# Neighbourhood attention and routed experts: keys and key masks one fp16 element further right in SBUF

### What does this kernel compute?

```python
qkv = xh @ w_qkv.T + b_qkv
qkv = qkv.reshape(B, H, W, 3, NH, d).transpose(3, 0, 4, 1, 2, 5)
q = qkv[0] * scale
k = qkv[1]
v = qkv[2]
...
ri = sh[:, None] + jnp.arange(K)[None, :]
ci = sw[:, None] + jnp.arange(K)[None, :]
kw = k[:, :, ri[:, :, None, None], ci[None, None, :, :], :]
vw = v[:, :, ri[:, :, None, None], ci[None, None, :, :], :]
attn = jnp.einsum('bnhwd,bnhiwjd->bnhwij', q, kw)
...
attn = attn + bias[None]
a = jax.nn.softmax(attn.reshape(B, NH, H, W, K * K), axis=-1)
a = a.reshape(B, NH, H, W, K, K)
out = jnp.einsum('bnhwij,bnhiwjd->bnhwd', a, vw)
```

### What was edited?

`k1` and `k2` get rows of KR * W + 2 elements in place of KR * W (KR is 14, W is 56), and the keys and the mask are written, and read by the score matmuls, from element 1 on.

```diff
+KO, KW = 1, KR * W + 2
...
-        "k1": sb("k1", [128, 2, HP, KR * W], F16),
-        "k2": sb("k2", [96, 2, HP, KR * W], F16),
+        "k1": sb("k1", [128, 2, HP, KW], F16),
+        "k2": sb("k2", [96, 2, HP, KW], F16),
...
-            queue.dma_start(ht["k1"][row:row + 32, s, :, :], k_part(src, s, r0, h)).then_inc(done, 16)
+            queue.dma_start(ht["k1"][row:row + 32, s, :, KO:KO + KR * W], k_part(src, s, r0, h)).then_inc(done, 16)
...
-    queue.dma_start(ht["k2"][32 * h:32 * h + 32, s, :, :], k_part(qk_hi, s, r0, h)).then_inc(done, 16)
+    queue.dma_start(ht["k2"][32 * h:32 * h + 32, s, :, KO:KO + KR * W], k_part(qk_hi, s, r0, h)).then_inc(done, 16)
...
-    queue.dma_start(ht["k2"][64:96, s], k_mask[cls].rearrange("p (a n) -> p a n", a=1).to_broadcast([32, HP, KR * W])
+    queue.dma_start(ht["k2"][64:96, s, :, KO:KO + KR * W], k_mask[cls].rearrange("p (a n) -> p a n", a=1).to_broadcast([32, HP, KR * W])
...
-                                           k[0:rows, s, hp, :].rearrange("p (r w) -> p r w", w=W
+                                           k[0:rows, s, hp, KO:KO + KR * W].rearrange("p (r w) -> p r w", w=W
                                                                          )[:, :, key_col(t):key_col(t) + KCOL],
```

### What did one profiled run look like?

How to read it: one execution, slowest core, us unless ns; L and a number is a source line. 1 busy time by engine, 2 the same in 40 slices (tenths; PEclk the granted TensorE clock), 3 DMA queues, 4 the chain that set the end, 5 groups by cost and what they waited for, 6 DMA issues and landing times. The chain is left out here.

```text
span 1131.1 us, 36473 instructions
## 1 busy us (share of the span) xinstructions
PE 1055.8 (93%) x11665; PEld 923.4 (82%) x11665; DVE 732.6 (65%) x2676; ACT 751.0 (66%) x1776; POOL 725.4 (64%) x782
## 2 busy tenths in 40 slices
PE   4899889999999987998799999999999999999995
PEld 2566669999999986887588888888888888888984
DVE  7888878999999985888777544444444444443442
ACT  3566669999999984656767556556556556556862
POOL 6423236766676761677778878666667666666565
PEclk9999989999999998998899999999999999999998
DMA  6888989879787846898777444443343444453522
GB/s 173 230 251 257 288 238 238 217 199 228 194 225 198 228 110 197 293 291 283 253 225 162 70 74 67 58 56 48 55 59 45 55 60 49 88 97 50 125 26 33
DMA packets 189817, 172.22 MB, mean 152 GB/s; under 512 B 74991, under 2 KB 170263, under 8 KB 189283
## 3 DMA queue, kind: packets, MB, share of 16 engines
q1 hardware_dynamic: 148594, 127.79, 42.8%
q0 software_dynamic: 21984, 31.18, 15.3%
q10 hardware_dynamic: 19104, 11.52, 4.5%
HBM read 94.61 MB, written 63.58 MB: 140 GB/s over the span
## 5 line engine op out<-in xcount | busy, mean ns | idle before, releaser
L1560 ACT ACTIVATE c_xn<-ce_ps,keep_b 128x256 f16<-128x256 f32 x392 | 202.0, 515 | 210.7 <-PE ce_ps L1402 206.0
L1891 DVE TENSOR_TENSOR c_x<-c_xt,c_xn 128x256 f16<-128x256 f32 x424 | 181.8, 432 | 155.5 <-ACT c_xt L1560 135.0
L1416 PE MATMUL ce_ps<-w2s,c_xn 128*128 x1696 | 282.1, 272 | 0.0
L1416 PE MATMUL ce_ps<-w2s,c_x 128*128 x848 | 231.1, 272 | 0.0
L993 POOL TENSOR_TENSOR b_p<-b_s,b_p 128x392 f16<-128x392 f32 x196 | 178.8, 933 | 79.3 <-DVE b_p L877 73.6
L1402 PE MATMUL ce_ps<-o_a_attn,w1s 128*128 128x256 f16 x1968 | 222.2, 273 | 1.9 <-DVE c_x L1891 1.8
L1402 PEld LDWEIGHTS ce_ps<-o_a_attn,w1s 128*128 x1968 | 186.1, 98 | 31.2 <-issue 2.8
L1560 ACT ACTIVATE c_xt<-ce_ps,keep_b 128x256 f32<-128x256 f32 x392 | 204.4, 521 | 0.0
L1416 PEld LDWEIGHTS ce_ps<-w2s,c_xn 128*128 128x128 f16 x1696 | 164.1, 98 | 22.3 <-issue 0.4
L1604 POOL DMA_INDIRECT out<-c_xs,o_a_attn x90 | 150.4, 1671 | 49.0 <-issue 19.9
L938 ACT ACTIVATE b_s<-h_o_hi,b_neg_max 128x196 f32<-128x196 f32 x392 | 167.3, 483 | 0.3 <-DVE b_neg_max L858 0.3
(11 more groups left out here) (195 smaller groups left out, 1729.4 us busy)
## 6 DMA issues: line engine op xcount, KB each, us to landing
h_v<-v_rows SPq DMA_DIRECT2D x98, 199.1 KB
a_w_in<-in_w SPq DMA_DIRECT2D x16, 512.0 KB, 4.5
c_w_in<-in_w SPq DMA_DIRECT2D x16, 512.0 KB, 5.2
v_rows<-h_v_sb SPq DMA_DIRECT2D x14, 455.0 KB, 7.0
a_x<-in_x SPq DMA_DIRECT2D x14, 448.0 KB, 6.1
qk_hi<-h_o_hi SPq DMA_DIRECT2D x14, 448.0 KB, 4.9
qk_lo<-h_o_lo SPq DMA_DIRECT2D x14, 448.0 KB, 5.7
attn<-o_a_attn ACTq DMA_DIRECT2D x192, 32.0 KB, 3.3
```

The source lines that it names most:

```text
L1416: mm = pe.matmul(ps_y[:, s, h * C:(h + 1) * C], g[:, s, hc, h * 128:(h + 1) * 128], w2s[:, bass.ds(experts[h], 1), w, a:a + C].rearrange(" ...
L1560: last = act.activation(dst, ps_h[:, hc % 4, 0:ST], ACT.Gelu, bias=b1_sb[:, bass.ds(e * HC + hc, 1)], scale=1.0 / WSCALE)
L1891: dve.tensor_tensor(g_lo[:, s, hc, :], gf[:, hc % 4, :], g_hi[:, s, hc, :], ALU.subtract).then_inc(gs_ok, 1)
```

### What were the times without the change?

| | before |
|---|---|
| time, median of 3 | 1135.17 us (1134.72 to 1136.75) |
| profiled execution | 1132.93 us, span 1131.1 us |
| TensorE busy (PE) | 1055.8 us, 93% of the span |
| VectorE (DVE) | 732.6 us, 65% |
| ScalarE (ACT) | 751.0 us, 66% |
| GpSimd (POOL) | 725.4 us, 64% |
| score matmuls, first and last start | 162.5 and 413.6 us |

### Did it help?

The kernel needs nearly the same time, 0.37% more.

| | before | after |
|---|---|---|
| median of 22 runs | 1135.28 us (1130.83 to 1139.14) | 1138.66 us (1135.91 to 1142.94) |
| ratio to before | | 1.0037, 95% interval 1.0026 to 1.0049 |
| span of the profiled execution | 1131.1 us | 1137.2 us |
| score matmuls, first and last start | 162.5 and 413.6 us | 162.5 and 418.5 us |

By the ratio the kernel became slower by 0.37%, about 4.2 us (the two medians differ by 3.4 us). The profiled attention stage begins at the same time and is 4.9 us longer.

The account below looks back on a forecast made before the run. VectorE was taken to bound the attention stage, so TensorE's 5.9 us saving would become waiting, with an estimated 0.5 us off from pipeline filling and moments where TensorE is behind: 1134.6 us, between 1131.0 and 1137.0.

Parts of the forecast that it names:

- the loads land in 4.2 us and would have to take two or three times as long to cost anything: Attention stage key loads: asked for more than half of a half-band (14 steps, 18 us) ahead, so no waiting was expected.
- slower keys: Keys written at a two-byte offset land later; 1 us of waiting in each of 14 half-bands gives 1149 us; slower 0.13.
- VectorE sets the steady pace: Attention stage: VectorE needs 1.285 us a step, 252 us for 196 steps, so what TensorE saves becomes waiting.
- the odd start costs 0.07 us for four score matmuls: Score matmuls of L783: windows at an odd element take 0.43 us, not 0.36; 84 steps fewer, 5.9 us less TensorE work.

Follow-up runs that it names:

- the 2-byte writes alone: Changed kernel's writes and longer rows, score matmuls reading from addresses of the old parity, against the kernel before: 1139.02 us, ratio 1.0038.
- the four other kernels without 2-byte writes: Against before: only other columns read, 0.9984; keys and masks 4 bytes further right, 1.0011; 32 bytes, 1.0001; changed row length, writes from element 0, 0.9982.

### Why was the prediction wrong?

The prediction was no change (1134.6 us, at most 1137.0), since VectorE sets the pace of the attention stage and late keys have time to spare. The change made the kernel 0.37% slower (1.0037, interval 1.0026 to 1.0049; 1138.66 us). The cause is the DMA writes of keys and masks: one fp16 element further right they start 2 bytes past a 4-byte boundary, and a packet of 1568 bytes takes 118 ns in place of 99. With those writes and windows that begin at elements of the old parity, the kernel took 1.0038 of before (1.0021 to 1.0056); with rows of the same length and, in six of seven tiles, the very windows of the changed kernel, but writes at multiples of 4 bytes, 0.9982 (0.9966 to 0.9998). These two kernels differ in one number of the source, the element at which the rows begin. It moves the reads along; the faster of the two is the one that reads as the changed kernel does.

- **Step that failed: the loads land in 4.2 us and would have to take two or three times as long to cost anything.** The prediction named slower keys as the way to a slower kernel. It set them aside because the loads of a half-band (14 steps of scores, 18 us) are asked for more than half of one ahead, and a landing takes 4.2 us; and it reckoned the cost in every half-band alike. The 4.2 us are the median of one group of loads over the whole kernel, and they grew to 4.8 us only. At the beginning of the attention stage the queues ask for the values of image 0, for keys, queries and mask of image 1, and for the constants of the stage behind, all at once, and from 160 to 190 us the DMA engines were full (share 1.04 before). There the last load of the second half-band, its mask, was asked for 9.2 us before its first step and took 8.0 us, not 4.2: 1.2 us were spare. After the change it took 10.6 us, a third more, and TensorE stood for 2.96 us (2.6 us with the 2-byte writes alone, 0.47 us with writes 32 bytes further right). In the first 10 us of the stage the full engines moved 188 GB/s in place of 216 (190 with the 2-byte writes alone, 212 to 226 in the kernels without them). They delay whatever they carry: queries asked for at the same time landed in 8.8 us in place of 7.2, and TensorE stopped four more times, for 0.59 to 1.81 us, each time 1.25 to 1.6 us after a packet on the queue of instructions. In all it stood for 6.9 us in the first 60 us, against 1.8 us before and 2.7 to 3.7 us in the four other kernels without 2-byte writes. From step 55 of 196 on, with the DMA engines at 0.87 of their time, the dearer packets cost nothing that shows: the changed kernel stays 4.8 us behind until the last step.
- **Step that held: VectorE sets the steady pace.** From cast to cast two steps took 2.57 us before and after, and 140 steps passed without a gain. The test is a weak one, as the next point shows: TensorE had only about 0.06 us per 14 steps to give.
- **Step that failed without effect on the sum: the odd start costs 0.07 us for four score matmuls.** Five of seven tiles went to an even start, and their blocks went from 0.43 to 0.40 us, not to 0.36; the two others went to 0.43. A half-band of 14 steps has 10 x 0.43 + 4 x 0.37 = 5.8 us of score blocks before and 10 x 0.40 + 4 x 0.43 = 5.7 after. So TensorE was saved about 0.06 x 14 = 0.8 us in the stage, and not the 5.9 us of the prediction. With a shift of two elements, all starts of the same parity as before, tile 6 went from 0.37 to 0.42 us: parity is not what sorts them. The section on the hardware says what does.

The risk could be read in the trace of before: at the beginning of the stage the DMA engines are full and the last load of the second half-band lands 1.2 us before it is used. How much it would cost could not be read there, as no row of it has the price of a write at 2 bytes past a 4-byte boundary; the prediction gave it none.

### What carries over to other kernels?

Before an SBUF buffer is shifted for a reader's sake, look at who writes it: packets of 1568 bytes written 2 bytes off a 4-byte boundary took 19% longer here, and an even number of elements, in the shift and in the length of a row, keeps the write at a multiple of 4 bytes (3 ns dearer, not 19). Price a dearer transfer by the busy share of the DMA engines in each stretch and not by the median landing: here it cost nothing that shows at a share of 0.87, and about 4 us in the first 60 us of the attention stage, at shares of 0.96 to 1.05, where other loads were delayed as well. An engine that paces the steady state says nothing of the filling of the pipeline; look at the first steps of a stage by themselves, and compare when each load lands with when it is used.

### What did the runs show of the hardware?

**DMA writes by offset.** Packets of 1568 bytes into SBUF took on average 99.0 ns in the buffers of before, 99.1 with 32 bytes of offset, 102.2 with 4 bytes, 101.7 with rows of 1572 bytes that begin at multiples of 4, and 118.1 and 116.1 in the two kernels with 2 bytes of offset. The Trainium skill, page "Collectives: The Full Stack", section "Rules for kernel authors", asks for 32-byte aligned buffers (for collectives), to prevent the hardware's read-modify-write. Here the step lies mostly at 4 bytes: 3 ns from 32 to 4, 14 to 16 ns more from 4 to 2. What the engine does with the odd half-word no run here shows. By the Trainium skill, page "SBUF — State Buffer", section "Operand start alignment", a DMA writes exactly the intended bytes also at 2 bytes past a 4-byte boundary (measured with bf16); the packets above are what it costs in time here.

**Full DMA engines and instructions.** In the first 60 us of the attention stage the traces of the seven kernels show 22 stops of TensorE of 0.19 to 2.01 us that end 1.25 to 1.65 us after a 16384-byte packet of the queue "q8 instruction", 17 of them in the middle of a block in which the program waits for nothing. That TensorE waited there for its instructions, fetched through the same full engines, is the reading that fits; no run tested it.

**Moving windows of 28 bytes.** From the start of four score matmuls to the transposes behind them, in the second step of a tile (the first takes up to 0.03 us longer), sorted by the byte at which a row of a window begins, modulo 16 and counted from the start of the buffer ("pieces" are the aligned 16-byte pieces that the row's 28 bytes touch):

| kernel, tiles | start mod 16 | pieces of 16 bytes | us |
|---|---|---|---|
| before, tile 0 and tile 6 | 0 and 4 | 2 | 0.36 to 0.37 |
| rows of 1600 bytes, written and read 4 bytes in, tile 0 | 4 | 2 | 0.36 to 0.37 |
| rows of 1600 bytes, written and read 4 bytes in, tile 6 | 8 | 3 | 0.42 to 0.43 |
| buffers of before, columns 6 to 38 read, tiles 1 to 5 | 12 | 3 | 0.42 to 0.43 |
| before, tiles 1 to 5 | 10 | 3 | 0.43 |
| buffers of before, columns 1 and 41 read, tiles 0 and 6 | 2 | 2 | 0.41 to 0.42 |
| rows of 1572 bytes written from element 0, columns 6 to 38 read, tiles 1 to 5 | 12 and 0, or 4 and 8, one for each head pair | 3 and 2 | 0.39 to 0.40 |

The timeline of TensorE with rows of 1600 bytes and 4 bytes of offset has the second and the third row of the table side by side: tile 6 twice, tile 0 twice.

```profile
284.98 0.61 PE L784 MATMUL b_ps_s<-h_k,h_q 128*128 128x196 f16 x4
285.42 0.61 PE L798 MATMUL b_ps_p<-h_ident,b_p 128*128 128x128 f16 x8
286.24 0.59 PE L784 MATMUL b_ps_s<-h_k,h_q 128*128 128x196 f16 x4
286.67 0.61 PE L798 MATMUL b_ps_p<-h_ident,b_p 128*128 128x128 f16 x8
287.64 0.53 PE L784 MATMUL b_ps_s<-h_k,h_q 128*128 128x196 f16 x4
288.01 0.61 PE L798 MATMUL b_ps_p<-h_ident,b_p 128*128 128x128 f16 x8
288.82 0.53 PE L784 MATMUL b_ps_s<-h_k,h_q 128*128 128x196 f16 x4
289.19 0.61 PE L798 MATMUL b_ps_p<-h_ident,b_p 128*128 128x128 f16 x8
```

Starts at a multiple of 4 bytes cost 0.36 to 0.37 us where the 28 bytes lie in two pieces of 16 and 0.42 to 0.43 where they reach into a third, and a block with one head pair of each kind lies between. The Trainium skill, page "SBUF — State Buffer", section "Specifications (TRN2)", gives SBUF 16-byte cachelines, with a penalty for each cross to a new one: the starts at a multiple of 4 bytes agree with it, by 0.06 us for four matmuls. Starts off 4 bytes cost 0.41 us even in two pieces, so something else costs there too; no run took it apart further. All starts are reckoned within the buffer; that the buffers themselves begin at a multiple of 16 bytes is an assumption that fits every row of the table.
